# Row maxima of softmax moved by 16-byte pieces from interleaved token tiles, in place of a transpose and 128-byte pieces

## The diff under test

Three things change together. A pass takes as its 128 tokens every fourth token of the unit (j, j + 4, ...) instead of 128 in a row, so that partition q of neg_max holds the values of tokens 4q to 4q + 3. The transpose into neg_rows goes, with its semaphores and the memset of neg_max, which now has a buffer for each of two units. The maxima are moved by two DMAs a unit, one for each head, each from 128 partitions of 16 bytes into one partition of 2 KB, instead of four DMAs with 8 rows of 128 bytes.

```diff
-        neg_max = sb("neg_max", [P, BLOCK], F32R)
-        neg_rows = sb("neg_rows", [P, BLOCK], F32R)
+        neg_max = sb("neg_max", [P, 2, 2, JT], F32R)
...
             def move_shift(u):
                 sp.wait_ge(max_done, u + 1)
                 wait(sp, score_ready, KT * (u - 1))
-                for r in range(P // BLOCK):
-                    rows = neg_rows[r * BLOCK:r * BLOCK + 2 * JT, :]
-                    heads = shift_rows[0:E + 1:E, u % 2, :].rearrange("h (j r i) -> h r j i", j=JT, i=BLOCK)
-                    sp.dma_start(heads[:, r].bitcast(F32), rows.bitcast(F32)).then_inc(shift_in[u % 2], 16)
+                for hd in range(2):
+                    sp.dma_start(shift_rows[hd * E:hd * E + 1, u % 2, :].rearrange("a (q j) -> a q j", j=JT).bitcast(F32),
+                                 neg_max[:, u % 2, hd, :].bitcast(F32)).then_inc(shift_in[u % 2], 16)
...
-            pool.memset(neg_max[:, :].bitcast(F32), 0.0).then_inc(max_zeroed, 1)
...
-                tokens = slice(u % 2 * BANK + j * P, u % 2 * BANK + (j + 1) * P)
+                tokens = slice(u % 2 * BANK + j, (u % 2 + 1) * BANK, JT)
...
                 if kt == 0:
-                    pe.wait_ge(shift_in[u % 2], 64 * (u // 2 + 1))
+                    pe.wait_ge(shift_in[u % 2], 32 * (u // 2 + 1))
...
                 if done[u] == PASSES:
                     dve.wait_ge(pass_read, n + 2)
-                    dve.wait_ge(max_zeroed, 1)
-                    dve.tensor_reduce(neg_max[:, 0:2 * JT].rearrange("p (h j) -> p h j", j=JT),
-                                      max_of[:, u % 2].rearrange("p k j h -> p h j k"),
-                                      AX.X, ALU.max, negate=True).then_inc(max_found, 1)
-                    dve.wait_ge(max_found, u + 1)
-                    wait(dve, shift_in[(u - 1) % 2], 64 * ((u + 1) // 2))
-                    dve.transpose(neg_rows[:, :].bitcast(F32), neg_max[:, :].bitcast(F32)).then_inc(max_done, 1)
+                    wait(dve, shift_in[u % 2], 32 * (u // 2))
+                    dve.tensor_reduce(neg_max[:, u % 2, :, :], max_of[:, u % 2].rearrange("p k j h -> p h j k"),
+                                      AX.X, ALU.max, negate=True).then_inc(max_done, 1)
```

More of the change, by code:

```diff
@@ L782, in build_attention @@
         max_done = sem("max_done")
-        max_zeroed = sem("max_zeroed")
-        max_found = sem("max_found")
         shift_in = [sem(f"shift_in{i}") for i in range(2)]
```

## The computation

```python
q = jnp.einsum('bnd,hde->bhne', query, Wq) * scale
k = jnp.einsum('bmd,hde->bhme', query, Wk)
v = jnp.einsum('bmd,hde->bhme', query, Wv)
logits = jnp.einsum('bhne,bhme->bhnm', q, k)
attn = jax.nn.softmax(logits, axis=-1)
out = jnp.einsum('bhnm,bhme->bnhe', attn, v)
...
return jnp.dot(out, Wp) + bp
```

## The kernel as it stood

| what | value |
|---|---|
| time, median of 3 | 1993.2 us (1987.92 to 1996.12) |
| the profiled execution's own time, and its span | 1987.92 us, 1986.2 us |
| PE busy | 1864.7 us (94%) |
| PEld (weight loads, beside PE) busy | 1201.0 us (60%) |
| DVE busy | 1213.7 us (61%) |
| ACT busy | 865.6 us (44%) |
| POOL busy | 1363.7 us (69%) |
| DMA packets, under 512 B | 134223, 58172 |
| mean granted TensorE clock | 0.97 |

### Its profile

How to read it: one execution, slowest core, us unless ns; L and a number is a source line. 1 busy time by engine, 2 the same in 40 slices (tenths; PEclk the granted TensorE clock), 3 DMA queues, 4 the chain that set the end, 5 groups by cost and what they waited for, 6 DMA issues and landing times. The chain is left out here.

```text
span 1986.2 us, 30776 instructions
## 1 busy us (share of the span) xinstructions
PE 1864.7 (94%) x11400; PEld 1201.0 (60%) x11400; DVE 1213.7 (61%) x2187; ACT 865.6 (44%) x1118; POOL 1363.7 (69%) x726
## 2 busy tenths in 40 slices
PE   7899999999999999789999998799999996788996
PEld 5555555556666565456665565456666553787886
DVE  6556666656666667656666657666666675554553
ACT  3344444434435454234445443243344532446663
POOL 1788778788667776587667776696678867443553
PEclk8999999999999999899999999899999998888999
DMA  4300000022111100022102000111111101622330
GB/s 147 84 22 17 22 17 28 17 65 80 44 38 45 31 22 17 22 76 91 43 23 65 17 23 17 58 56 49 38 48 34 33 12 60 207 89 86 120 107 33
DMA packets 134223, 104.25 MB, mean 52 GB/s; under 512 B 58172, under 2 KB 120764, under 8 KB 133052
## 3 DMA queue, kind: packets, MB, share of 16 engines
q1 hardware_dynamic: 131004, 93.81, 15.7%
q0 software_dynamic: 3072, 8.46, 1.2%
HBM read 69.15 MB, written 29.43 MB: 50 GB/s over the span
## 5 line engine op out<-in xcount | busy, mean ns | idle before, releaser
L941 POOL TENSOR_TENSOR prob_sum<-prob_sum,probs 128x1024 f32<-128x1024 f32 x384 | 922.8, 2403 | 230.5 <-ACT probs L1152 199.5
L1208 DVE TENSOR_REDUCE max_of<-spare_ps 128x1 f32<-128x512 f32 x1024 | 656.9, 683 | 366.9 <-PE spare_ps L1035 347.9
L1152 ACT ACTIVATE probs<-score_ps 128x1024 f32<-128x1024 f32 x512 | 504.6, 1025 | 696.2 <-PE score_ps L1056 661.4
L1070 PE MATMUL av_ps<-probs,v 128*64 128x512 f32 x2048 | 488.9, 603 | 3.9 <-issue 3.8
L1070 PEld LDWEIGHTS av_ps<-probs,v 128*64 128x64 f32 x2048 | 130.5, 137 | 248.7 <-issue 227.6
L1035 PE MATMUL spare_ps<-k_hi,q_hi 64*128 64x512 f32 x1024 | 234.6, 448 | 32.6 <-DVE max_of L1208 31.9
L937 POOL TENSOR_TENSOR prob_sum<-probs 128x1024 f32<-128x1024 f32 x64 | 152.4, 2382 | 148.3 <-ACT probs L1152 148.3
L1035 PEld LDWEIGHTS spare_ps<-k_hi,q_hi 64*128 64x128 f32 x1024 | 101.6, 187 | 228.0 <-issue 193.4
L1056 PE MATMUL score_ps<-q_hi,k_hi 64*128 64x512 f32 x1024 | 214.7, 412 | 1.1 <-DVE o_in L1245 0.9
L1056 PE MATMUL score_ps<-shift_rows,ones 64*128 64x512 f32 x1024 | 209.7, 397 | 0.0
L1056 PE MATMUL score_ps<-q_hi,k_lo 64*128 64x512 f32 x1024 | 208.0, 395 | 0.0
(11 more groups left out here) (204 smaller groups left out, 2399.4 us busy)
## 6 DMA issues: line engine op xcount, KB each, us to landing
o_transposed<-o_out SPq DMA_DIRECT2D x64, 256.0 KB, 2.0
w_raw<-in_L_ffn_W_dram SPq DMA_DIRECT2D x16, 1024.0 KB, 5.8
o_in<-o_transposed SPq DMA_DIRECT2D x26, 512.0 KB, 3.9
w_raw<-in_L_attn_Wq_dram SPq DMA_DIRECT2D x64, 64.0 KB, 2.3
w_raw<-in_L_attn_Wk_dram SPq DMA_DIRECT2D x64, 64.0 KB, 2.2
wv_raw<-in_L_attn_Wv_dram SPq DMA_DIRECT2D x32, 128.0 KB, 2.7
shift_rows<-neg_rows SPq DMA_DIRECT2D x256, 1.0 KB
x<-in_x_dram SPq DMA_DIRECT2D x4, 1024.0 KB, 5.9
```

What stands on the lines that cost most here:

```text
L941: pool.tensor_tensor(out, out, probs[:, n % RING], ALU.add).then_inc(prob_added, 1)
L1070: last = pe.matmul(av_ps[hd * E:(hd + 1) * E, :], v[:, quad % 2, kt, 2 * first_head + hd, :], probs[:, n % RING, hd, :], start=(kt == 0), ...
L1152: act.activation(probs[:, n % RING], score_ps[n % 2][:, :, :], ACT.Exp).then_inc(probs_ready, 1)
L1208: dve.tensor_reduce(max_of[:, u % 2, kh, j, hd:hd + 1], bank[:, :], AX.X, ALU.max).then_inc(pass_read, 1)
```

## Forecast, written ahead of the run

TensorE's matmuls were taken to set the pace, with PE busy for 94% of the span. About -2 us for VectorE and DMA and +3 us for loads that show gave 1994 us, range 1980 to 2032 us.

## On the chip

The edit cost 1.3% of the run time.

The changed kernel takes 2017.51 us (median of 4 runs, 2015.8 to 2018.59) against 1992.84 us before (4 runs, 1987.92 to 1996.12): 24.7 us more, a ratio of 1.0126 (95% interval 1.0103 to 1.0147). The ratios in this document are estimated with their own intervals and differ by up to 0.0006 from the quotients of the medians. The two profiled executions took 1987.92 us, the shortest of its kernel, and 2020.08 us, so sums taken from the two traces may come out some us larger than the 24.7 us.

A forecast was written before the change was run, and what follows sets the result against it.

The forecast's parts named there:

- The likeliest case: Whole kernel: time within 0.5% of the kernel before, given a chance of 0.57.
- the way to a slower kernel: Passes' weight loads: stride doubles each column's time, 100 ns more a load, 31 to 51 us, about 2034 us; three in ten.
- the term of 3 us for loads that show: Passes' strided weight loads on TensorE: mostly hidden under the matmul ahead, adding +3 us in all.
- a margin of 40 ns: Passes' weight loads: the matmul follows 0.23 us after the load's start, leaving some 40 ns for a longer load.
- the 16-byte pieces: DMAs of the maxima: 256 pieces a unit instead of 32 of 128 bytes; even 2 us more to landing stays hidden.
- the 64 transposes: VectorE: dropping 64 transposes of 0.212 us, 13.6 us in all, credited with 1 to 3 us.

## Afterwards

### Why the prediction was right in its range and wrong in its point

The prediction said 1994 us, within 0.5% of before, with 1980 to 2032 us as the range. The kernel took 2017.51 us against 1992.84 us, 1.26% slower. The likeliest case missed. The range of 1980 to 2032 us held the time, and the strided load was named in it as the way to a slower kernel, but partly by luck: priced as it was, that way led to 2034 us, outside the range, and the time stayed inside because only about half of the passes paid.

**The main cause** is the weight load of the passes. Reading every fourth float32, 16 bytes apart, makes a load of 128 columns take 305 ns instead of 184. With this stride put alone into the kernel before, the kernel took 2015.8 us against 1993.99 us; with contiguous tokens put back into the changed kernel it took 1997.32 us. In 214 of 500 passes, those that TensorE runs behind a product with v or behind the matmul that sums the exponentials (the "sum"), the load does not start under an earlier matmul, and the time around each pass grew by 104 ns, 22.3 us together.

**The step that failed** was the term of 3 us for loads that show; what showed was 22.3 us and more. The term rested on "the load runs under the matmul ahead of it" with a margin of 40 ns, read off one pass, at 500.66 us of the trace before, where that is true. It is true of about half of them. The row of the same load already said so: PEld stood idle for 228.0 us ahead of this line, 193.4 us of it with no releaser; spread over the passes behind a product with v or a sum, that fits the 0.81 us of idle time that the timeline shows ahead of such a load. At 507.55 us the kernel before starts the load and its matmul together, and in such places 104 of the 121 ns more are paid. Where the load did run ahead, the margin was larger than I read: 305 ns against 235 ns to its matmul cost nothing, 782 ns from the load ahead to the load behind against 785 ns before.

**The price of the slower case**, in which the stride doubles the time of each column, was put at 31 to 51 us, from 100 ns more a load and 60 to 100 ns shown by each of 512 passes. The load grew by 121 ns, so the 100 ns, taken from loads of 128 and 64 columns, were near. But the cost was not some part of it in every pass: it was 104 ns in 214 and nothing in 248.

**Its chance**, three in ten, looks low now, though one outcome does not show that. At a step of 8 bytes, two elements to a run of 16, the load took 192 ns and the kernel 1997.09 us; at 16 bytes, one element to each, 305 ns and 2017.51 us. The Trainium skill, "SBUF — State Buffer", in the note on cachelines under "Door 1: The DMA port swizzle", wants at least two hits in each line of 16 bytes for full bandwidth, and by that rule the runs agree. Where the same note goes on to count a stride of "4 fp32" as free, the measurement decides: it is the one that took 305 ns.

Behind a score, the matmul is recorded 235 ns after the start of its load of 305 ns. The Trainium skill, "TensorE: Matmul & The Clock Gate", "Architectural detail: the array is 16× 32×32, not 1× 128×128", has a matmul begin before its weight load completes; the trace agrees there. Behind a product with v or a sum it is recorded 2 ns after the start of the load, but that record grew with the load (a pair from 0.50 to 0.62 us), so it does not tell when the matmul began its work.

**What held:** the 16-byte pieces stayed hidden. They land after 2.0 us, at most 3.2 us, and the scores that need them start at least 9.7 us after the maxima are found (median 17.4 us). PE has no wait for them in the trace, and with contiguous tokens and the same small pieces the kernel is 1.0012 times the kernel before (0.9999 to 1.0024).

**What gave nothing:** the 64 transposes, 13.6 us of VectorE, for which 1 to 3 us were credited. With them gone and the loads contiguous, PE still waited 34.4 us for VectorE's reductions, against 31.9 us before, and the median was 3.3 us up, not down. So the time freed on VectorE did not shorten PE's waits for it.

An attempt at hiding the longer load failed. With every pass placed behind a score the kernel took 2055.76 us with contiguous and 2069.83 us with strided tokens. 240 loads still could not start early, and the 14.1 us between the two fit 240 times the 59 ns by which those grew in the mean. Why a load behind a product with v or a sum never starts early stays open: no run tried it.

### What to carry to other kernels

A layout that saves a transpose on an engine off the critical path is paid for by whoever reads with the stride. Where that was a weight load of 128 columns of float32, on the engine that sets the pace, a step of 16 bytes added 121 ns to 184 ns, and one of 8 bytes added 8 ns. To price a longer load, count in the trace how many loads start under a running matmul and how many start together with their own: one timeline row of the good kind says nothing of the rest, and here the 228.0 us of idle time of PEld ahead of the line told that there were others.

### What was not expected of the hardware

- The cost of the stride is not in proportion to it: 184 ns contiguous, 192 ns at 8 bytes, 305 ns at 16 bytes, for 128 columns of float32.
- A load that starts under a running matmul may take 305 ns with its matmul 235 ns behind it, and shows nothing of its length in the time around it.
- Each of the 128 DMAs, of 128 pieces of 16 bytes, lands in 2.0 us in the median, and the clock, 0.97 in both profiles, did not move with any of this.
